# A fused transformer block on Trainium2: the raw attention output is taken from the banks by VectorE, the opening is transposed tile by tile, and 13 filler matmuls are left out

## The chip, the cores and the metric

The kernel runs on all 8 cores of one Trainium2 chip, each with the same program and its own two sequences. The metric is the device time of the slowest core in microseconds. A core has TensorE (PE in the profile, with its weight loads as PEld), VectorE (DVE), ScalarE (ACT), GpSimd (POOL) and SyncE (SP, which here issues DMAs). Each engine works through its own instructions in order; semaphores are the only tie between them. Matmuls write to PSUM, eight banks of 128 partitions by 512 float32; VectorE and ScalarE take results out of the banks.

## The reference

`x` is 16 sequences of 256 tokens and 128 channels, float32. All the rest is weights. Cut to what is computed:

```
def pattention(x, K, V):                       # "attention over parameters"
    a = softmax(128**-0.5 * x @ K.T)
    return a @ V

def attn(x):                                   # x is already a layer norm of the input
    h = layer_norm(x)
    k, q, v = pattention(h, kK, kV), pattention(h, qK, qV), pattention(h, vK, vV)   # 128 rows each
    o = causal_sdpa(heads(q), heads(k), heads(v))                                   # 16 heads of 8
    x = pattention(o, pK, pV) + x
    return pattention(layer_norm(x), fK, fV) + x                                    # 512 rows

def ffn(x):                                    # ternary weights, scale mean(|W|)
    return relu(x @ quantize(W1).T + b1) @ quantize(W2).T + b2

x = x + layernorm(attn(layernorm(x)))
x = x + layernorm(ffn(layernorm(x)))
```

## The kernel before

Each core has two sequences, A and B, each of two tiles (t = 0, 1) of 128 tokens. The work of a sequence goes through these stages:

- **Opening and projections.** VectorE makes statistics and centres the input (`h_ln`), TensorE transposes it (`qkv_ln_T`), ScalarE copies it out (`qkv_lnT`, to `hT`), and one matmul per tile against 384 columns gives the logits of q, k and v (`qkv_logits`, L881). VectorE takes maxima (`qkv_max`) and forms the bias (`qkv_bias`, which needs the reciprocal standard deviation from GpSimd, `qkv_rstd`), ScalarE exponentiates (`qkv_exp`), VectorE normalises (`qk_prob`), TensorE transposes the probabilities (`k_prob_T`, `q_prob_T`, `v_prob_T`) and multiplies by V (`k`, L895; `q`; `v`). Each result of k and q is split into a high and a low part, which DMAs carry into "strips" (`stack_high` on ScalarE's queue, `stack_low` on SP's).
- **Attention.** It is done in units of the causal triangle. For unit u of `ROW_QUADS`, `row` computes scores with the queries in the partitions, after `row_mask_first` has laid the mask in the bank, and VectorE takes their maxima, four per unit (`attn_max`, L700). The maxima are transposed (`max_T`), copied by ScalarE and carried by SP (`move_max`) into a row of the strips, so that the transposed scores (`col_mask_first`, `col`, L992) come with the maximum subtracted. ScalarE exponentiates them (`attn_exp`), and `pv` (L1013) multiplies by V with an added column of ones, into the bank `out0` or `out1`. That raw output is copied to SBUF by `attn_out`, transposed by `att_T`, and divided by its row sums (`proj_o` on VectorE).
- **Tail**, per tile: output projection (`o_T`, `proj_logits`, `proj_max`, `proj_exp`, `proj_prob_T`, `proj_out`, `proj_y`), the mix, which is the second pattention against 512 rows (`mix_...`), then the layer norm (`z_norm`, `z_T`) and the feed-forward part (`up`, `ffn_relu`, `down`, `ffn_stats`, `ffn_ln`), with the quantised weights that GpSimd makes (`quantize`, after `weight_sums` and `weight_threshold`). `store` sends each tile out.

The order of the work is written out for each engine: a list of pieces that `in_order` issues one after the other. A piece waits on named steps of other engines (`wait_ge` on a `Track`). The banks are shared out by the list `USES`, in the order of TensorE's work: `await_bank` finds the user before in the same bank and waits for the engine that empties it. So when a copy moves to another engine, the wait of the next user of the bank moves with it:

```
elif name in ("out0", "out1"):
    pe.wait_ge(*owner.act_pv.at(name))
```

Fillers are matmuls of `ones` by `ones` whose result nobody reads: `warm` (L847, `WARM` = 10 of them, in two records each), `fill_opening` (L851) and `fill(name, 2)` (L857), which waits for a bank of its own. The opening of a sequence is one piece for both tiles: `qkv_ln_T` (L873) waits for the second tile's `ln1` and puts both transposes into bank a, and one ScalarE copy of 256 columns takes them out. The loads stand on SP's queue in the order x of A, KT, the fK part of pfKT, W, the two b, V, pfV, and last the pK part of pfKT in eight small DMAs (`load_pK`, L318).

## Time and profile before

| | |
|---|---|
| median of 3 runs | 73.44 us (73.34 to 73.97) |
| the profiled execution, time | 73.42 us |
| its span on the slowest core (core 3) | 71.6 us |
| spans of the 8 cores | 70.0 to 71.6 us |
| TensorE busy | 65.2 us (91%), 668 records |
| VectorE busy | 51.1 us (71%), 165 |
| ScalarE busy | 43.7 us (61%), 126 |
| GpSimd busy | 30.1 us (42%), 56 |
| DMA | 3.89 MB, mean 54 GB/s |

The span runs from the first to the last instruction of one core; the time of the execution holds about 1.8 us more around it. Busy time counts an instruction from start to end. Matmuls overlap each other, so a TensorE that is shown busy is not one at its peak. A float32 matmul of the kind used here stands as two records, a transpose as one. Rows of a timeline can merge instructions ("x2"). The granted clock is that which the throttle grants; records of equal shape that take twice as long stand beside a granted clock of 1.00 in this trace.

### The profile page before, as it was taken

What the parts mean: (1) busy time and instruction counts of PE and PEld (TensorE: products, weight loads), DVE (VectorE), ACT (ScalarE), POOL (GpSimd) and SP (SyncE); (2) the same over time, 40 slices, a digit from 0 to 9 for tenths busy, and PEclk for the clock granted to TensorE, in tenths of its full rate; (3) what the DMA queues carried; (4) which work ended last, traced back from release to release, by engine and by line L of the source; (5) the groups of instructions that cost most, each with busy time, mean ns of one, the idle gap of its engine ahead of it and who ended that gap; (6) DMA issues with size and microseconds to landing.
All of it is one profiled execution on the core that took longest, in us unless ns stands there. A gap on an engine that the chain in (4) does not pass through costs nothing.

```text
span 71.6 us, 1899 instructions; the slowest of 8 cores (70.0 to 71.6 us)
## 1 busy us (share of the span) xinstructions
PE 65.2 (91%) x668; PEld 49.7 (69%) x668; DVE 51.1 (71%) x165; ACT 43.7 (61%) x126; POOL 30.1 (42%) x56
## 2 busy tenths in 40 slices
PE   4999996999999999989999999999889899999910
PEld 4999575867655546737678865958647689899900
DVE  4890499693799997993945516847999998764660
ACT  3942299995304089498639999765745785539100
POOL 5879799100000000000000599999994263343230
PEclk9999999999999999999999999999999999999999
DMA  0979920029066000000000000000000000001021
GB/s 4 249 152 258 293 93 14 0 88 344 21 226 212 10 0 0 14 0 0 0 14 5 0 5 0 9 0 0 0 0 0 0 9 0 0 0 35 6 71 39
DMA packets 3481, 3.89 MB, mean 54 GB/s; under 512 B 464, under 2 KB 2832, under 8 KB 3472
## 3 DMA queue, kind: packets, MB, share of 16 engines
q1 hardware_dynamic: 2784, 3.12, 14.4%
q10 hardware_dynamic: 688, 0.66, 2.8%
q8 instruction: 5, 0.08, 0.4%
q14 instruction: 4, 0.03, 0.2%
HBM read 1.90 MB, written 0.26 MB: 30 GB/s over the span
## 4 chain that ended last, share of the span: by engine, by line
PE 71%; DVE 18%; issue 3%; ACT 2%; POOLq 1%; POOL 1%; DVEq 0%
DVE a_nmax L700 8%; PE bank_d L847 6%; PE bank_a L1013 4%; PE bank_c L1061 4%; PE bank_b L840 3%; PE bank_a L840 3%; PE bank_d L1077 3%; PE bank_c L1013 3%; PE bank_c L840 2%; PE bank_d L851 2%; PE bank_b L963 2%; PE bank_a L980 2%; PE bank_b L1095 2%; DVE q_nmax L647 2%; PE bank_a L895 2%
## 5 line engine op out<-in xcount | busy, mean ns | idle before, releaser
L441 POOL TENSOR_TENSOR p_rstd<-p_mv,power 128x1 f32<-128x1 f32 x4 | 2.2, 562 | 27.4 <-DVE p_mv L739 27.4
L700 DVE TENSOR_REDUCE a_nmax<-bank_b 128x2 f32<-128x512 f32 (+1 forms) x8 | 5.5, 686 | 1.7 <-PE bank_d L963 1.7
L539 ACT ACTIVATE probs<-bank_c 128x512 f32<-128x512 f32 x7 | 4.0, 601 | 2.8 <-PE bank_d L992 2.8
L847 PE MATMUL bank_d<-ones 128*128 128x128 f32 x20 | 4.6, 429 | 1.0 <-DVE ones L613 1.0
L847 PEld LDWEIGHTS bank_d<-ones 128*128 128x128 f32 x20 | 4.3, 331 | 1.0 <-DVE ones L613 1.0
L539 ACT ACTIVATE probs<-bank_a 128x512 f32<-128x512 f32 x6 | 3.5, 600 | 1.1 <-PE bank_b L992 0.8
L539 ACT ACTIVATE probs<-bank_d 128x512 f32<-128x512 f32 x7 | 4.1, 607 | 0.0
L700 DVE TENSOR_REDUCE a_nmax<-bank_d 128x2 f32<-128x512 f32 (+1 forms) x6 | 4.1, 683 | 0.0
L992 PE MATMUL bank_d<-strips 32*128 32x128 f32 x28 | 4.1, 286 | 0.0
L451 POOL TENSOR_TENSOR z_rstd<-z_mv,power 128x1 f32<-128x1 f32 x4 | 2.2, 542 | 4.5 <-DVE z_mv L788 4.5
L431 POOL TENSOR_SCALAR W_neg<-W_sb,W_nthr 128x512 f32<-128x512 f32 x2 | 4.0, 2009 | 0.0
L433 POOL TENSOR_SCALAR W_pos<-W_sb,W_thr 128x512 f32<-128x512 f32 x2 | 4.0, 1999 | 0.0
L456 POOL TENSOR_TENSOR u_rstd<-u_mv,power 128x1 f32<-128x1 f32 x4 | 2.1, 544 | 3.7 <-DVE u_mv L798 3.7
L992 PE MATMUL bank_c<-strips 32*128 32x128 f32 x28 | 3.7, 287 | 0.0
L992 PE MATMUL bank_a<-strips 32*128 32x128 f32 x24 | 3.5, 285 | 0.0
L700 DVE TENSOR_REDUCE a_nmax<-bank_a 128x2 f32<-128x512 f32 (+1 forms) x5 | 3.4, 683 | 0.0
L700 DVE TENSOR_REDUCE a_nmax<-bank_c 128x2 f32<-128x512 f32 (+1 forms) x5 | 3.4, 682 | 0.0
L963 PE MATMUL bank_b<-strips 32*128 32x256 f32 (+1 forms) x20 | 3.3, 310 | 0.0
L963 PE MATMUL bank_d<-strips 32*128 32x128 f32 (+1 forms) x16 | 3.3, 306 | 0.0
L992 PEld LDWEIGHTS bank_d<-strips 32*128 32x128 f32 x28 | 3.2, 184 | 0.1
L1013 PE MATMUL bank_a<-probs,v_head 128*32 128x128 f32 x96 | 3.2, 276 | 0.0
L992 PEld LDWEIGHTS bank_a<-strips 32*128 32x128 f32 x24 | 2.7, 184 | 0.6 <-issue 0.5
(283 smaller groups left out, 230.3 us busy)
## 6 DMA issues: line engine op xcount, KB each, us to landing
strips<-kq_parts SPq DMA_DIRECT2D x4, 256.0 KB, 3.3
W_sb<-in_W SPq DMA_DIRECT2D x1, 512.0 KB, 6.7
strips<-kq_parts ACTq DMA_DIRECT2D x2, 256.0 KB, 2.5
pfV_sb<-in_pfV SPq DMA_DIRECT2D x1, 320.0 KB, 6.4
pfKT_sb<-in_pfKT SPq DMA_DIRECT2D x1, 256.0 KB, 5.6
out<-x_out SPq DMA_DIRECT2D x4, 64.0 KB, 1.6
KT_sb<-in_KT SPq DMA_DIRECT2D x1, 192.0 KB, 3.4
V_sb<-in_V SPq DMA_DIRECT2D x1, 192.0 KB, 6.0
```

Source lines behind the costliest of these rows:

```text
L431: nc.gpsimd.tensor_scalar(W_neg[:, i, :], W_sb[:, i, :], W_nthr[:, i:i + 1], 1.0, ALU.is_lt, ALU.mult)\
L433: nc.gpsimd.tensor_scalar(W_pos[:, i, :], W_sb[:, i, :], W_thr[:, i:i + 1], 1.0, ALU.is_gt, ALU.mult)\
L441: nc.gpsimd.tensor_tensor(s.p_rstd[:, t:t + 1], s.p_mv[:, t, 1:2], power[:, 0:1], ALU.pow)\
L451: nc.gpsimd.tensor_tensor(s.z_rstd[:, t:t + 1], s.z_mv[:, t, 1:2], power[:, 0:1], ALU.pow)\
L539: nc.scalar.activation(dst, bank_of(s, f"col{u}", g)[:].rearrange("p (a b) -> p a b", a=G), ACT.Exp)\
L700: nc.vector.tensor_reduce(s.a_nmax[:, t, g, js[0]:js[-1] + 1], bank_of(s, f"row{u}", g)[:].rearrange("p (a b) -> p a b", a=len(js)), axis= ...
L840: last = nc.tensor.transpose(bank_[:, i * P:(i + 1) * P], src, ident[:])
L847: mm(A.d[:, 0:P], ones[:], ones[:], start=True, stop=True)
L963: last = mm(bank_of(s, f"row{u}", g)[:, n * keys:(n + 1) * keys], strip[:, 1, t * P:(t + 1) * P], strip[:, 0, 0:keys], start=False, stop=j ...
L992: last = mm(bank_of(s, f"col{u}", g)[:, j * P:(j + 1) * P], strip[:, 0, keys * P:(keys + 1) * P], strip[:, 1, t * P:(t + 1) * P], start=j ...
L1013: last = mm(bank_of(s, f"out{t}")[32 * g:32 * g + 32, half * P:(half + 1) * P], v_rows[:, keys, at:at + 32], probs, start=(j, keys) == (0, ...
L1061: mm(tail_bank(s, t, "mix_logits")[:], s.fT[:, tile(t)], fKT_centred[:], start=True, stop=True)\
```

## The change

- The copy `attn_out` leaves ScalarE for VectorE; the track `act_pv` becomes `dve_pv`, and the waits of `att_T` and of the bank's next user follow it. VectorE does it for A0 between the maxima of B's units 0 and 1, for A1 after `proj_max` of A0, for B0 after `proj_y` of A0, for B1 after `mix_bias` of A0.
- The opening is done by tile: `qkv_ln_T` and `qkv_lnT` take t, each tile's transpose goes to its own bank (b or c, the bank of its logits), and `qkv_logits` waits for its own tile's copy.
- Fillers: `WARM` 10 to 8; `fill_opening` 8 to 5; `fill6`, `fill7`, `fill3`, `fill2` (two matmuls each) are gone, `fill4` stays and `fill0` stands after A's first row unit. That is 13 matmuls less.
- SP's loads: W goes ahead of the fK part, the eight pK loads go ahead of V, the two b loads go last.
- GpSimd: B's `qkv_rstd` goes ahead of the clearing of A's `v_head`; that clearing comes after both `x1_rstd` and a `keep_x1`; the first `quantize` goes ahead of `proj_rstd` of A0.
- The lists of ScalarE, VectorE and TensorE and the list of banks are written anew, with pieces moved by a few places: `weight_sums` on ScalarE from after `max_T` of A1 to before `proj_exp` of A0, `k_low` and `q_low` of A behind B's first `qk_prob`, `z_norm` of A0 ahead of `mix_max` of B1, `proj_out` of B1 behind the first `mix_prob_T` of A1, `z_T` and the first `up` of A0 ahead of `mix_out` of B0 and of B1's `mix_prob_T`, `down` of B0 ahead of `up` of B1.

```diff
-            s.pe_qkv = track("pe_qkv", ["ln_T", "logits0", "logits1"])
+            s.pe_qkv = track("pe_qkv", ["ln_T0", "ln_T1", "logits0", "logits1"])
-            s.act_ln = track("act_ln", ["lnT"])
+            s.act_ln = track("act_ln", ["lnT0", "lnT1"])
-            s.act_pv = track("act_pv", ["out0", "out1"])
+            s.dve_pv = track("dve_pv", ["out0", "out1"])
-        WARM = 10
+        WARM = 8
 # SP
-                (load_x, A), (load, KT_sb[:], KT, K_loaded),
-                (load, pfKT_sb[:, NP:NP + NF], pfKT[:, NP:NP + NF], f_loaded),
-                (load, W_sb[:].rearrange("p a c -> p (a c)"), W, W_loaded), (load, b1_sb[:], b[:, 0:FC], b_loaded),
-                (load, b2_sb[:], b[:, FC:FC + C], b_loaded), (load, V_sb[:].rearrange("p a c -> p (a c)"), V, V_loaded),
-                (load, pfV_sb[:].rearrange("p a c -> p (a c)"), pfV, pf_loaded), (load_pK,)])
+                (load_x, A), (load, KT_sb[:], KT, K_loaded), (load, W_sb[:].rearrange("p a c -> p (a c)"), W, W_loaded),
+                (load, pfKT_sb[:, NP:NP + NF], pfKT[:, NP:NP + NF], f_loaded), (load_pK,),
+                (load, V_sb[:].rearrange("p a c -> p (a c)"), V, V_loaded),
+                (load, pfV_sb[:].rearrange("p a c -> p (a c)"), pfV, pf_loaded), (load, b1_sb[:], b[:, 0:FC], b_loaded),
+                (load, b2_sb[:], b[:, FC:FC + C], b_loaded)])
 # GpSimd
-                (qkv_rstd, A), (clear_v, A), (qkv_rstd, B), (x1_rstd, A), (x1_rstd, B), (clear_v, B), (keep_x1, B, 0),
-                (keep_x1, B, 1), (make_centring,), (keep_x1, A, 0), (proj_rstd, A, 0), (keep_x1, A, 1), (quantize, 0),
-                (proj_rstd, A, 1), (quantize, 1), (mix_rstd, A, 0), (proj_rstd, B, 0), (proj_rstd, B, 1),
+                (qkv_rstd, A), (qkv_rstd, B), (x1_rstd, B), (x1_rstd, A), (keep_x1, A, 0), (clear_v, A),
+                (make_centring,), (keep_x1, A, 1), (clear_v, B), (quantize, 0), (keep_x1, B, 0), (proj_rstd, A, 0),
+                (keep_x1, B, 1), (proj_rstd, A, 1), (quantize, 1), (mix_rstd, A, 0), (proj_rstd, B, 0),
 # ScalarE
-            def qkv_lnT(s):
-                act.wait_ge(*s.pe_qkv.at("ln_T"))
-                copy(s.hT[:], s.a[:, 0:T], scale=SCALE).then_inc(*s.act_ln.done("lnT"))
+            def qkv_lnT(s, t):
+                act.wait_ge(*s.pe_qkv.at(f"ln_T{t}"))
+                copy(s.hT[:, t * P:(t + 1) * P], (s.b, s.c)[t][:, 0:P], scale=SCALE)\
+                    .then_inc(*s.act_ln.done(f"lnT{t}"))
-            def attn_out(s, t):
-                act.wait_ge(*s.pe_pv.at(("pv0", "pv2")[t]))
-                copy(s.oT_raw[:, :, t * P:(t + 1) * P], bank_of(s, f"out{t}")[:, 0:T].rearrange("p (a b) -> p a b", a=2))\
-                    .then_inc(*s.act_pv.done(f"out{t}"))
 # VectorE
+            def attn_out(s, t):
+                dve.wait_ge(*s.pe_pv.at(("pv0", "pv2")[t]))
+                nc.vector.tensor_copy(s.oT_raw[:, :, t * P:(t + 1) * P],
+                                      bank_of(s, f"out{t}")[:, 0:T].rearrange("p (a b) -> p a b", a=2))\
+                    .then_inc(*s.dve_pv.done(f"out{t}"))
+                (q_low, B), (attn_max, A, 0), (attn_max, A, 1), (attn_max, A, 2), (attn_max, B, 0), (attn_out, A, 0),
+                (attn_max, B, 1), (proj_o, A, 0), (attn_max, B, 2), (proj_max, A, 0), (attn_out, A, 1),
+                (proj_rsum, A, 0), (proj_prob_T, A, 0), (proj_o, A, 1), (weight_threshold,), (proj_y, A, 0),
+                (attn_out, B, 0), (proj_max, A, 1), (proj_o, B, 0), (proj_rsum, A, 1), (proj_prob_T, A, 1),
 # TensorE
-            def qkv_ln_T(s):
+            def qkv_ln_T(s, t):
                 pe.wait_ge(*pool_prep.at("ident"))
-                pe.wait_ge(*s.dve_ln.at("ln1"))
-                transposes(s.a, [s.h_ln[:, t, :] for t in range(NT)]).then_inc(*s.pe_qkv.done("ln_T"))
+                pe.wait_ge(*s.dve_ln.at(f"ln{t}"))
+                nc.tensor.transpose((s.b, s.c)[t][:, 0:P], s.h_ln[:, t, :], ident[:])\
+                    .then_inc(*s.pe_qkv.done(f"ln_T{t}"))
-                (warm,), (qkv_ln_T, A), (fill_opening, A), (fill_opening, A), (fill_opening, A), (qkv_logits, A, 0),
-                (qkv_ln_T, B), (qkv_logits, A, 1), (qkv_logits, B, 0), (qkv_logits, B, 1), (fill_opening, A),
-                (fill_opening, A), (fill_opening, A), (fill_opening, A), (k_prob_T, A), (fill_opening, A),
+                (warm,), (qkv_ln_T, A, 0), (qkv_ln_T, A, 1), (qkv_logits, A, 0), (qkv_ln_T, B, 0), (qkv_ln_T, B, 1),
+                (qkv_logits, A, 1), (qkv_logits, B, 0), (fill_opening, A), (fill_opening, A), (fill_opening, A),
+                (fill_opening, A), (qkv_logits, B, 1), (k_prob_T, A), (fill_opening, A), (q_prob_T, A), (v_prob_T, A),
...
```

## Rows read from the trace of the kernel before

**Rows 1.** span (us) and granted clock of cores.

```profile
core 3: 71.6 us, clock 1.000
core 4: 70.0 us, clock 0.992
```

**Rows 2.** stages: start:end, length, busy us by engine, clock, DMA, GB/s.

```profile
8.92:16.00 7.08, 6.50 (x40) 4.77 (x39) 6.19 (x24) 6.87 (x28) 3.66 (x9) 1.00 0.12 45
19.46:32.20 12.74, 12.24 (x145) 7.15 (x144) 12.18 (x22) 6.59 (x16) 0.00 (x0) 1.00 0.19 66
32.00:50.00 18.00, 17.98 (x292) 13.33 (x292) 10.24 (x35) 14.16 (x38) 9.67 (x8) 1.00 0.01 3
50.00:57.30 7.30, 6.44 (x42) 4.71 (x41) 6.90 (x30) 4.46 (x14) 4.94 (x7) 1.00 0.00 0
57.30:67.70 10.40, 10.40 (x89) 9.88 (x88) 7.37 (x31) 6.16 (x24) 4.05 (x8) 1.00 0.03 9
```

**Rows 3.** chain of waits, opening: start us, us, what.

```profile
1.04 4.64 PE bank_d L847 x20
...
6.11 1.20 PE bank_d L851 x6
7.31 0.66 PE bank_b L881 x2
...
14.29 0.45 PE bank_b L857 x4
```

**Rows 4.** timeline: start us, us, engine, line, operation, [idle <-releaser].

```profile
6.14 0.38 ACT L473 ACTIVATE hT<-bank_a 128x256 f32<-128x256 f32 x1 [1.69 <-PE bank_a L840]
```

**Rows 5.** timeline at the second v_head memset; last row core 4.

```profile
10.29 0.95 POOL L401 MEMSET v_head<- 128x1024 f32 x1
10.32 0.94 DVE L654 TENSOR_SCALAR q_bias<-q_nmax,q_rstd 128x3 f32<-128x3 f32 x1
...
11.73 0.44 PE L840 MATMUL bank_a<-ident,q_prob 128*128 128x128 f32 x2 [0.58 <-DVE q_prob L666]
...
9.65 0.66 DVE L666 TENSOR_SCALAR q_prob<-q_exp,q_rsum 128x128 f32<-128x128 f32 x3
```

**Rows 6.** a group by line (busy, mean ns); timeline, TensorE.

```profile
L675 DVE COPY vT_prob<-bank_b 128x256 f32<-128x256 f32 x2 | 0.8, 424 | 0.5 <-PE bank_b L840 0.5
...
31.11 0.59 PE L980 MATMUL bank_a<-col_mask,ident_bf 128*128 128x512 bf16 x2 [0.19 <-DVE a_nmax L700]
```

**Rows 7.** timelines of ScalarE and VectorE.

```profile
36.51 0.37 ACT L557 ACTIVATE p_exp<-bank_c,p_nmax 128x128 f32<-128x128 f32 x1 [1.10 <-DVE p_nmax L717]
...
38.77 0.29 DVE L711 TENSOR_TENSOR o_ln<-bank_c,o_rsum 128x128 f32<-128x128 f32 x1
```

**Rows 8.** timelines of GpSimd and VectorE, first quantisation.

```profile
41.17 2.01 POOL L431 TENSOR_SCALAR W_neg<-W_sb,W_nthr 128x512 f32<-128x512 f32 x1
...
46.51 0.58 POOL L441 TENSOR_TENSOR p_rstd<-p_mv,power 128x1 f32<-128x1 f32 x1
...
45.38 0.21 DVE L750 TENSOR_SCALAR m_bias<-m_nmax,p_rstd 128x1 f32<-128x1 f32 x1
```

**Rows 9.** timeline of GpSimd in the mix.

```profile
54.80 0.54 POOL L451 TENSOR_TENSOR z_rstd<-z_mv,power 128x1 f32<-128x1 f32 x1 [0.86 <-DVE z_mv L788]
```

**Rows 10.** SP's timeline; DMA issues (us to landing); V's first reader.

```profile
3.51 0.43 SPq L309 DMA_DIRECT2D V_sb<-in_V  x1
...
4.46 5.52 SPq L318 DMA_DIRECT2D pfKT_sb<-in_pfKT  x8
...
KT_sb<-in_KT SPq DMA_DIRECT2D x1, 192.0 KB, 3.4
V_sb<-in_V SPq DMA_DIRECT2D x1, 192.0 KB, 6.0
...
12.71 0.30 PEld L895 LDWEIGHTS bank_a<-qkT_prob,V_sb 128*128 128x128 f32 x2
```

**Rows 11.** one line: ns min/median/max, first and last start us.

```profile
L851 PE MATMUL bank_d<-ones x16: 273/275/421, 5.9 to 12.1; 128*128 128x128 f32 x16
```

More of the change, by code:

```diff
@@ L262, in build_block @@
-                (A, "o_T:0", (6,)), (B, "col0", (1, 7, 2, 0)), (A, "logits:0", (6,)), (B, "max_T1", (3,)),
-                (A, "prob_T:0", (5,)), (A, "att_T:1", (6,)), (A, "fill3", (3,)), (A, "out:0", (4,)), (A, "sums", (5,)),
-                (A, "o_T:1", (1,)), (B, "col1", (3, 7, 6, 2)), (B, "out0", (0,)), (B, "col2", (4, 5, 1, 3)),
-                (A, "logits:1", (7,)), (A, "ln_T:0", (6,)), (B, "att_T:0", (2,)), (A, "prob_T:1", (0,)),
-                (A, "mix_logits:0", (6,)), (B, "o_T:0", (7,)), (A, "out:1", (4,)), (B, "out1", (2,)),
@@ new lines, in build_block @@
+                (A, "logits:0", (0,)), (B, "max_T1", (1,)), (A, "prob_T:0", (7,)), (A, "att_T:1", (0,)),
+                (A, "sums", (1,)), (A, "out:0", (5,)), (A, "o_T:1", (7,)), (B, "col1", (6, 4, 0, 1)), (B, "out0", (3,)),
+                (B, "col2", (2, 5, 7, 6)), (A, "logits:1", (4,)), (B, "att_T:0", (3,)), (A, "ln_T:0", (0,)),
+                (A, "prob_T:1", (1,)), (B, "o_T:0", (4,)), (A, "mix_logits:0", (3,)), (A, "out:1", (0,)),
+                (B, "out1", (2,)), (A, "ln_T:1", (1,)), (B, "logits:0", (5,)), (B, "att_T:1", (7,)),
@@ new lines, in build_block @@
+                (A, "mix_logits:1", (6,)), (B, "o_T:1", (4,)), (B, "prob_T:0", (0,)), (A, "mix_prob_T0:0", (3,)),
+                (A, "mix_prob_T1:0", (2,)), (B, "logits:1", (1,)), (B, "out:0", (5,)), (A, "mix_out:0", (7,)),
+                (B, "prob_T:1", (4,)), (B, "ln_T:0", (0,)), (A, "mix_prob_T0:1", (3,)), (B, "out:1", (2,)),
+                (B, "mix_logits:0", (1,)), (A, "mix_prob_T1:1", (5,)), (B, "ln_T:1", (4,)), (A, "mix_out:1", (6,)),
+                (B, "mix_logits:1", (0,)), (B, "mix_prob_T0:0", (7,)), (B, "mix_prob_T1:0", (3,)), (A, "z_T:0", (2,)),
@@ L1022, in att_T @@
             def att_T(s, t):
-                pe.wait_ge(*s.act_pv.at(f"out{t}"))
+                pe.wait_ge(*s.dve_pv.at(f"out{t}"))
                 await_bank(s, f"att_T:{t}")
@@ L1119, in _ @@
-                (row, A, 0), (row_mask_first, A, 1), (row, A, 1), (centre_keys,), (fill, "fill7", 2), (max_T, A, 0),
-                (row_mask_first, A, 2), (fill, "fill6", 2), (row, A, 2), (col_mask_first, A, 0), (col, A, 0),
-                (row_mask_first, B, 0), (row, B, 0), (max_T, A, 1), (row_mask_first, B, 1), (pv, A, 0), (row, B, 1),
-                (col, A, 1), (att_T, A, 0), (col_mask_first, A, 2), (col, A, 2), (row_mask_first, B, 2), (row, B, 2),
-                (pv, A, 1), (max_T, B, 0), (o_T, A, 0), (col_mask_first, B, 0), (proj_logits, A, 0), (pv, A, 2),
```

121 lines of the change are left out of this document (57 added, 64 removed).

## The prediction

> **What bounds the kernel now.** I first read the spans of the cores, then the busy times of five stages, then the chain of waits, and at last the timeline around each edit. Core 4, with the same program, takes 1.6 us less than the slowest core [rows 1]. The stages show a bound that changes hands [rows 2]. From 8.92 to 16 us ScalarE is busy 6.87 of 7.08 us (the exponentials and copies of the three projections). From 19.46 to 32.2 VectorE is busy 12.18 of 12.74 us (the row maxima). From 32 to 50, and again from 57.3 to 67.7, TensorE has no gap. Between these two, from 50 to 57.3, TensorE idles 7.30 - 6.44 = 0.86 us and VectorE is nearly full. So the new place of the copy matters only in the second stage, fillers only where a useful matmul stands behind them, and the opening shifts everything after it, as core 4 shows.
>
> **The opening, by tile.** The chain begins with 20 warm-up matmul records in 4.64 us, then two transposes until 6.11, then three fillers (6 records) for 1.20 us, then the first logits at 7.31 [rows 3]. ScalarE had the transposed input ready at 6.14 + 0.38 = 6.52 [rows 4], so 0.79 us of the wait for the fillers is bought by nothing. After the change there are 16 warm-up records (4.64 x 16/20 = 3.71, to 4.75), both transposes (0.43, to 5.18), a copy of one tile (half of 0.38, with its latency about 0.3), and the logits start near 5.48. Records of that time run at half pace: a filler record takes 0.20 to 0.23 us in rows 3 against 0.11 later (4 records in 0.45 us, also rows 3), which is 1.2 against 2.4 GHz, though the granted clock is shown as 1.00 throughout [rows 2]. The logits pair, 0.66 us at full pace, then takes about 1.32 and ends at 6.80 instead of 7.97: the first exponential, with which the ScalarE stage opens at 8.92 [rows 2], comes 1.1 us earlier.
>
> Not all of that arrives. In the kernel before, the clearing of B's v_head on GpSimd (10.29, 0.95 us) overlaps small VectorE operations, and these end only with it: a bias of only 128x3 elements takes 0.94, and the q_prob operations follow at once; the transposes of q_prob start at 11.73, 0.49 us after the memset ends [rows 5]. Core 4 had its three q_prob operations done in 0.66 us from 9.65, ahead of that memset, and it keeps its 1.6 us to the end [rows 1, 5]. After the change GpSimd computes B's rstd first, and clears A's v_head after both rstd pairs and one product: one memset less in front (about 1.2 us), a product of 0.4 more, so it starts near 10.29 - 1.2 + 0.4 = 9.5 and ends near 10.45. VectorE is then just at the same operations. The transposes follow at 10.45 + 0.49 = 10.94, against 11.73: a gain of 0.79. The Trainium skill (SBUF — State Buffer, "Who interferes with whom") states that VectorE in its two-port modes and GpSimd share a port pair as an exclusive lock, the later one blocking fully; by that rule this edit moves a memset that was under idle VectorE time onto its busiest time, and the trace's 0.94 us agrees. Without the lock the gain would be the full 1.1. I take -0.75, with ends 0 (the clock, below) and -1.5 (core 4).
>
> **VectorE takes the raw output.** The four copies leave ScalarE and become VectorE copies out of the banks. The same shape and source stands in the trace as the copy of vT_prob, 424 ns [rows 6]. Copy A0 stands between the maxima of B's unit 0 and unit 1, in the VectorE-bound stage. Behind it are eight maxima, and TensorE waits for those: the column masks of A's unit 2 begin at 31.11 after an idle wait on a maximum [rows 6]. The bank of the fourth group of A's unit 1 columns is also released by this copy, and the transposes of the raw output wait for B's first unit 1 maximum as before; both come the same 0.4 later. So +0.40. The other three copies fall in 32 to 50 us, where VectorE is busy 10.24 of 18 us [rows 2]: nothing, and what they free on ScalarE (14.16 of 18 busy) shortens nothing while TensorE has no gap. Ends: 0 (a gap before B's first maximum absorbs it) and +1.7 (all four at 0.42 on the path).
>
> **Fillers.** 13 filler matmuls go: two of warm-up and three of the opening are in the sum above, the rest stand in gaps. Fill7 and fill6 stand ahead of the maxima's transpose and of row A2; VectorE works without a pause there, so the end of a maximum still decides. Fill3 (0.45 us) stands before an output that waits for a VectorE copy, and the next transpose waits for the o_ln operation that ends at 38.77 + 0.29 = 39.06 whatever the fillers do [rows 7]. The last fill is behind all results. Sum: 0, at most -0.4 if the trace hides a wait. The sums of the weights' magnitudes move on ScalarE from an earlier idle time to the gap before the first proj_exp, 1.10 us long [rows 7], which two passes over 512 columns just fill: 0, and up to 1.1 us for the reader of that exponential if the gap has closed.
>
> **GpSimd's queue.** The first quantisation now stands before the rstd of A0. From its start at 41.17 to the next rstd at 46.51 it takes 5.34 us [rows 8]. The threshold comes about 1.1 us earlier and everything another 0.35, so it ends near 45.1 and the rstd near 45.7, minus the product moved ahead; the reader is the bias at 45.38, now near 45.0 [rows 8]. VectorE's queue holds A1's output in front of it. A delay of up to 0.5 us falls on a VectorE with room; 0. In return the second quantisation ends about 1.5 us sooner, and the rstd of B0 and A0's second rstd no longer wait for it.
>
> **The mix.** Of the 0.86 us idle between 50 and 57.3, the change puts work into the gaps: A1's first two probability transposes go ahead of B1's projection output, which waits, and the z transpose and first up product of A0 go ahead of waits for probability copies. z itself cannot come before its rstd at 54.80 + 0.54 [rows 9]. I take half, -0.45; ends 0 and -0.86. The order of the last products only permutes 10.40 us of TensorE work; the last output now follows the last up product directly, whose relu could cost up to +0.3.
>
> **Sum.** -0.75 + 0.40 - 0.45 = -0.80 us. The profiled execution took 73.42 us (span 71.6 and 1.8 around it), 0.02 below the median of the runs. 73.42 - 0.80 = 72.6 us.
>
> **Rivals.** (1) V comes late: the one that ends slower. The eight small loads of pK, 5.52 us of issue, now stand ahead of V. Two loads take 4.46 - 3.51 = 0.95 to issue, so pK starts at 2.56 and V is issued at 8.08 instead of 3.51 [rows 10]. V landed 6.0 us after issue in heavy traffic; KT, of equal size, 3.4 us. So V lands between 11.5 and 14.1; the first product with V, at 12.71 before [rows 10], would start at 11.96. It decides if landing takes over 3.9 us. For 3.4 speaks that the traffic of the loads has nearly gone by 8 us. At 6.0 the stage starts 2.1 late: 74.7 us.
> (2) The clock rises later with fewer warm-up matmuls. TensorE had worked from 1.04 to near 7 when core 3's filler records went from 421 to 275 ns, with only the two transposes between [rows 3, 11]. After the change the time before the rise holds transposes and a wait. If the rise comes some 3 us later, logits and fillers at double time reach the q_prob transposes at about 11.65, and the opening gives nothing: 73.4. The skill (TensorE: Matmul & The Clock Gate, "Part 4: PE-mode transpose") says that transposes do not count as activity for the clock, which speaks for this rival; no row here tests it.
> (3) VectorE becomes the bound wherever a copy stands: +1.7 in place of +0.4, 73.9. Against it stand its idle times after 32 us.
> (4) The freed ScalarE and early rstd let the mix close all its idle time, and the memset is missed as on core 4: 71.7.
>
> **How the numbers follow.** The forecast has 0.50, of which 0.38 lies under 72.7; rival 4 has 0.12, rival 2 0.16, rival 3 0.10, rival 1 0.12. One per cent (0.73 us) is about what this kernel's measurement tells from no change. Faster (under 72.7): 0.38 + 0.12 = 0.50. Slower (over 74.2): rival 1 and 0.01 of rivals 2 and 3, 0.13. Within: 0.37. The range 71.7 to 74.0 leaves out rival 1 and a few hundredths more.
>
> **What would show it.** In the profile after: first logits near 5.5, first exponential near 7.8, q_prob transposes near 10.9 with a v_head memset ending just before; the first product with V waiting for no load; B's unit 1 maxima 0.4 later relative to its unit 0; TensorE idle in the mix nearer 0.4; span near 70.8. It is wrong if filler and logits records stay at 421 ns well past 7 us, if a product with V waits for a DMA, or if the 32 to 50 stage gains gaps.

## The result: 74.6 us, slower than before and outside the range

The changed kernel takes 74.61 us (median of 4 runs, 74.34 to 74.67) against 73.41 us for the kernel before on the same chip. The ratio is 1.014, with a 95% interval of 1.010 to 1.019. The forecast was 72.6 us in a range of 71.7 to 74.0. The profiled execution took 74.57 us, with a span of 72.8 us on its slowest core. (Ratios and counts of executions leave out those in which a slower state of the chip held some cores at a granted clock under 0.97; b2_opening, below, has one left and so no ratio.)

The first view is the spans of the cores. Before, seven of eight lay between 71.2 and 71.6 us and one came early [rows 1]. Now there are two groups:

```profile
core 0: 72.6 us, clock 0.992
core 1: 70.8 us, clock 0.997
core 2: 72.8 us, clock 0.994
core 3: 72.8 us, clock 0.990
core 4: 71.1 us, clock 1.000
core 5: 71.0 us, clock 0.995
core 6: 70.8 us, clock 0.994
core 7: 72.6 us, clock 0.989
```

Four cores have the span that was forecast (70.8) or nearly so; the other four are 1.5 to 2.0 us longer, and the slowest sets the time. In the other three executions the longer spans (72.5 to 72.9) fell on cores 1 and 5, on core 7 alone, and on cores 0 and 5, so it is no property of a core. Both groups of cores run the same program, so the timelines of core 3 and core 5 can be laid side by side. The columns are start us, us, engine, line, operation, count. TensorE on core 3:

```profile
4.99 0.45 PE L877 MATMUL bank_b<-ident,h_ln 128*128 128x128 f32 x1 [0.17 <-DVE h_ln L769]
5.23 0.42 PE L877 MATMUL bank_c<-ident,h_ln 128*128 128x128 f32 x1
5.89 1.62 PE L883 MATMUL bank_b<-KT_sb,hT 128*128 128x384 f32 x2 [0.24 <-ACT hT L472]
7.30 0.42 PE L877 MATMUL bank_b<-ident,h_ln 128*128 128x128 f32 x1
7.73 1.49 PE L883 MATMUL bank_c<-KT_sb,hT 128*128 128x384 f32 x2
9.01 1.21 PE L883 MATMUL bank_b<-KT_sb,hT 128*128 128x384 f32 x2
...
12.77 0.44 PE L841 MATMUL bank_a<-ident,q_prob 128*128 128x128 f32 x2 [1.00 <-DVE q_prob L660]
```

And on core 5:

```profile
5.89 0.88 PE L883 MATMUL bank_b<-KT_sb,hT 128*128 128x384 f32 x2 [0.30 <-ACT hT L472]
6.61 0.27 PE L877 MATMUL bank_b<-ident,h_ln 128*128 128x128 f32 x1
6.83 0.81 PE L883 MATMUL bank_c<-KT_sb,hT 128*128 128x384 f32 x2
...
10.82 0.44 PE L841 MATMUL bank_a<-ident,q_prob 128*128 128x128 f32 x2 [1.00 <-DVE q_prob L660]
```

Both start the first logits at 5.89. On core 3 every record of TensorE then takes 1.6 to 1.8 times the time of its like on core 5 (0.42 against 0.27 us for a transpose, 1.49 against 0.81 for the second logits pair) until the third logits pair, which starts at 9.01. The two levels are 1.2 and 2.4 GHz, and the view of busy times by stretch has this row for core 3, in which the granted clock (the field after the five busy times) stands at 1.00 all the same:

```profile
5.80:10.30 4.50, 4.41 (x11) 2.69 (x12) 2.02 (x7) 1.64 (x7) 3.75 (x9) 1.00 0.63 180
```

Below, "the rise" is the moment from which TensorE's records have their short durations, and a core is called late when it keeps the long ones through its first two logits pairs, as core 3 does.

The q_prob transposes come at 12.77 us on core 3, 1.04 later than before [rows 5], and at 10.82 on core 5, where the forecast had 10.94. From there on the two cores do the same in the same time. The next table cuts the time at four landmarks of the timelines. Each stretch is a difference on one core, all in us; "maximum" stands for the operations of `attn_max`, the first taken at its start and the last at its end:

| stretch | before, core 3 | after, core 3 | after, core 1 | forecast of the difference |
|---|---|---|---|---|
| start to q_prob transposes | 11.73 | 12.77 | 10.82 | -0.75 |
| to the first maximum | 7.73 | 7.59 | 7.56 | 0 |
| first to last maximum | 16.79 | 17.10 | 17.11 | +0.40 |
| last maximum to end of x_out | 33.30 | 33.28 | 33.30 | -0.45 |
| end of x_out | 69.55 | 70.74 | 68.79 | |

The sum on core 3 is 1.04 - 0.14 + 0.31 - 0.02 = 1.19 us, the whole of the loss. The opening is the loss; the rest of the change costs 0.15. The last two of these stretches repeat within 0.15 us between the cores of every trace, so the experiments below are read by them where the total is too coarse. The one before them repeats only on the cores that come late to the q_prob transposes; a core that comes early (9.96 in c3_zlate, below) can take 8.38 us for it.

### The profile page after: what moved, and what is told of

It is laid out like the page before. It is cut to its first block, busy times and chain, and to the rows that moved or that the text cites. A ratio compares the mean times of both kernels' runs of the same rounds, so it can differ in the third digit from the quotient of the medians.

```text
span 72.8 us, 1853 instructions; the slowest of 8 cores (70.8 to 72.8 us)
## 1 busy us (share of the span) xinstructions
PE 64.4 (88%) x642; PEld 46.6 (64%) x642; DVE 53.6 (74%) x169; ACT 42.5 (58%) x124; POOL 30.1 (41%) x56
## 4 chain that ended last, share of the span: by engine, by line
PE 44%; DVE 32%; ACT 8%; issue 7%; DMA 4%; POOLq 1%; POOL 1%; DVEq 0%
DVE a_nmax L694 12%; DMA x_in<-in_x 4%; ACT probs L539 4%; PE bank_b L1015 3%; PE bank_c L1015 3%; PE bank_b L883 2%; DVE q_bias L648 2%; ACT q_exp L509 2%; PE bank_c L883 2%; PE bank_d L841 2%; PE bank_c L994 2%; PE bank_c L982 2%; DVE v_head L686 2%; DVE m_nmax L743 2%; PE bank_d L1015 1%
## 5 line engine op out<-in xcount | busy, mean ns | idle before, releaser
L509 ACT ACTIVATE q_exp<-bank_c,q_bias,q_rstd 128x128 f32<-128x128 f32 x6 | 2.7, 455 | 1.2 <-DVE q_bias L648 1.2
L694 DVE TENSOR_REDUCE a_nmax<-bank_b 128x2 f32<-128x512 f32 (+1 forms) x5 | 3.4, 679 | 0.0
L965 PE MATMUL bank_d<-strips 32*128 32x256 f32 (+1 forms) x20 | 3.3, 310 | 0.0
L994 PE MATMUL bank_b<-strips 32*128 32x128 f32 x20 | 3.3, 283 | 0.0
L1015 PE MATMUL bank_b<-probs,v_head 128*32 128x128 f32 x96 | 3.2, 276 | 0.1
L994 PEld LDWEIGHTS bank_c<-strips 32*128 32x128 f32 x32 | 2.9, 184 | 0.7 <-issue 0.2
L539 ACT ACTIVATE probs<-bank_b 128x512 f32<-128x512 f32 x5 | 3.1, 617 | 0.3 <-PE bank_a L994 0.3
L883 PE MATMUL bank_b<-KT_sb,hT 128*128 128x384 f32 x4 | 2.8, 811 | 0.2 <-ACT hT L472 0.2
L509 ACT ACTIVATE q_exp<-bank_b,q_bias,q_rstd 128x128 f32<-128x128 f32 x6 | 2.7, 456 | 0.5 <-DVE q_bias L648 0.5
L994 PEld LDWEIGHTS bank_b<-strips 32*128 32x128 f32 x20 | 2.6, 185 | 0.5 <-issue 0.4
```

What stands on the lines that cost most here:

```text
L509: nc.scalar.activation(s.q_exp[:, t, i, :], (s.b, s.c)[t][:, i * NP:(i + 1) * NP], ACT.Exp, bias=s.q_bias[:, t, i:i + 1], scale=s.q_rstd[: ...
L539: nc.scalar.activation(dst, bank_of(s, f"col{u}", g)[:].rearrange("p (a b) -> p a b", a=G), ACT.Exp)\
L694: nc.vector.tensor_reduce(s.a_nmax[:, t, g, js[0]:js[-1] + 1], bank_of(s, f"row{u}", g)[:].rearrange("p (a b) -> p a b", a=len(js)), axis= ...
L883: mm((s.b, s.c)[t][:, 0:3 * NP], s.hT[:, t * P:(t + 1) * P], KT_sb[:], start=True, stop=True)\
L965: last = mm(bank_of(s, f"row{u}", g)[:, n * keys:(n + 1) * keys], strip[:, 1, t * P:(t + 1) * P], strip[:, 0, 0:keys], start=False, stop=j ...
L994: last = mm(bank_of(s, f"col{u}", g)[:, j * P:(j + 1) * P], strip[:, 0, keys * P:(keys + 1) * P], strip[:, 1, t * P:(t + 1) * P], start=j ...
```

## The experiments

**b1_fewer: the kernel before with nothing but the fewer fillers.**

```diff
-        WARM = 10
+        WARM = 8
-                (warm,), (qkv_ln_T, A), (fill_opening, A), (fill_opening, A), (fill_opening, A), (qkv_logits, A, 0),
+                (warm,), (qkv_ln_T, A), (qkv_logits, A, 0),
```

> The kernel before with the fillers of the opening's start alone taken out: 8 warm-up matmuls for 10, and no fillers between A's transposes and its logits. Theory C: on some cores the logits run at half pace to 9 us or later, two groups of spans appear, the slowest core at 72 to 73, time 73.8 to 74.8. Without C the first logits come 1.5 us earlier and the time is equal or down to 72.9.

Measured: 74.72 us (ratio 1.018, 1.016 to 1.020), spans of 70.9 to 71.3 on five cores and 72.8 on three. The timeline of TensorE on core 3 shows the same half pace:

```profile
6.22 1.62 PE L881 MATMUL bank_b<-KT_sb,hT 128*128 128x384 f32 x2 [0.56 <-ACT hT L473]
8.05 1.49 PE L881 MATMUL bank_c<-KT_sb,hT 128*128 128x384 f32 x2
...
12.99 0.44 PE L840 MATMUL bank_a<-ident,q_prob 128*128 128x128 f32 x2 [1.15 <-DVE q_prob L666]
```

The missing fillers alone, with the old opening, old copies and old orders, cost as much as the whole change. In its four executions, three, four, five and four of the eight cores had spans of 72.8 to 73.0.

**a1_filler: the changed kernel with one filler back**, between A's transposes and the first logits.

```diff
-                (warm,), (qkv_ln_T, A, 0), (qkv_ln_T, A, 1), (qkv_logits, A, 0),
+                (warm,), (qkv_ln_T, A, 0), (qkv_ln_T, A, 1), (fill_opening, A), (qkv_logits, A, 0),
```

> The changed kernel with one opening filler put back, between A's two transposes and its first logits, where TensorE idles from 5.65 to 5.89 us on the slow cores; it costs at most 0.4 us of TensorE at half pace. Theory C (the pace of TensorE doubles late on four of the eight cores, because the opening keeps it less busy): the logits of every core reach the full pace by about 7 us, the q_prob transposes start at 10.8 to 11.3 on all cores, the slowest span falls from 72.8 to about 71.1, time near 72.8 (ratio to before about 0.99). Theory M (the slow cores are slow because v_head memsets on GpSimd block VectorE): q_prob transposes stay at 12.5 to 12.8 on some cores, time near 74.5. Theory D (the loss is in the copy on VectorE, in the attention stage): time unchanged near 74.6, or 0.2 worse.

Measured: 73.06 us, ratio 0.995 (0.994 to 0.997), one group of cores (70.6 to 71.3 on seven, 69.6 on one). Core 7, the slowest:

```profile
5.44 0.63 PE L852 MATMUL bank_d<-ones 128*128 128x128 f32 x2
5.89 1.30 PE L883 MATMUL bank_b<-KT_sb,hT 128*128 128x384 f32 x2
7.03 0.27 PE L877 MATMUL bank_b<-ident,h_ln 128*128 128x128 f32 x1
```

The filler stands where TensorE waited 0.24 us for ScalarE's copy on core 3 of the changed kernel. The logits start at 5.89 as without it, and TensorE reaches full pace within the first pair: it takes 1.30 instead of 1.62, and the next transpose 0.27. Each kernel taken against the kernel before beside it, one matmul is worth 1.5 us (74.61 - 73.41 against 73.06 - 73.37).

**a7_warm10: the changed kernel with WARM = 10** and no filler behind the transposes.

> The changed kernel with 10 warm-up matmuls in place of 8 and no filler behind the transposes. The two more warm-up matmuls end at about 5.7 us on cores at half pace, after h_ln is there, so the transposes wait up to 0.7 us. Theory C in the form that any TensorE work before the first logits will do: all cores reach full pace by about 7 us, slowest first logits near 6.6, time 73.0 to 73.4. In the form that the wait between transposes and logits must be filled: two groups of spans stay, time above 74.

Measured: 73.11 us, ratio 0.996 (0.994 to 0.998), one group. More warm-up ahead of the transposes does what the filler behind them does, although it ran on to 5.68 us on core 3 and its logits began at 6.35. TensorE's wait of 0.24 us between transposes and logits was still there on that core, so it is not this wait by itself that keeps the pace low.

**e1_transposes: a transpose in the filler's place.** The filler is replaced by a third transpose with a result that nobody reads.

```diff
+            def fill_T(s):
+                nc.tensor.transpose(s.d[:, T:T + P], s.h_ln[:, 1, :], ident[:])
-                (warm,), (qkv_ln_T, A, 0), (qkv_ln_T, A, 1), (qkv_logits, A, 0),
+                (warm,), (qkv_ln_T, A, 0), (qkv_ln_T, A, 1), (fill_T, A), (qkv_logits, A, 0),
```

> The changed kernel with one more transpose of A's second tile (its result is not used) between A's transposes and the first logits, in the place where a1_filler has its filler matmul (2 records). Theory S (the clock's rise wants matmul work, and a transpose is not counted, as the Trainium skill says in TensorE: Matmul & The Clock Gate, Part 4: PE-mode transpose): the extra transpose does what no filler does, some cores keep logits of 1.2 to 1.6 us a pair until 9.3 us or later, q_prob transposes at 12.7 to 13.0 there, spans of 72.6 to 73.2, total 74.6 as the changed kernel. Theory T (any work of TensorE in the gap does it): one group of cores, full pace by 7.3 us, q_prob transposes at 11.2 at the latest, total 73.1 as a1_filler.

Measured: 73.02 us, ratio 0.995 (0.994 to 0.997), one group, 69.9 to 71.3. The core with the longest first pair is core 6:

```profile
5.44 0.42 PE L855 MATMUL bank_d<-ident,h_ln 128*128 128x128 f32 x1
5.89 1.53 PE L886 MATMUL bank_b<-KT_sb,hT 128*128 128x384 f32 x2
7.26 0.27 PE L880 MATMUL bank_b<-ident,h_ln 128*128 128x128 f32 x1
```

The transpose served as well as the filler. The prediction's rival 2 was argued with the view that transposes are no activity for the clock; the effect was real, but this reason for it is not borne out.

The Trainium skill (TensorE: Matmul & The Clock Gate, "Part 4: PE-mode transpose") says that the full clock does not engage for them. Here the measurement decides (73.02 us and spans up to 71.3, against 74.61 us and spans up to 72.9 without it), for one float32 transpose with matmuls before and behind.

**a4_filler_memset: a1_filler with GpSimd's clearings moved**, A's back to the place right behind A's rstd, B's behind all but the last `keep_x1`.

```diff
-                (qkv_rstd, A), (qkv_rstd, B), (x1_rstd, B), (x1_rstd, A), (keep_x1, A, 0), (clear_v, A),
-                (make_centring,), (keep_x1, A, 1), (clear_v, B), (quantize, 0), (keep_x1, B, 0), (proj_rstd, A, 0),
+                (qkv_rstd, A), (clear_v, A), (qkv_rstd, B), (x1_rstd, B), (x1_rstd, A), (keep_x1, A, 0),
+                (make_centring,), (keep_x1, A, 1), (keep_x1, B, 0), (clear_v, B), (quantize, 0), (proj_rstd, A, 0),
```

> The variant with the filler, and with A's v_head cleared on GpSimd right after A's rstd as in the kernel before, and B's cleared behind all four keep_x1 pieces. Theory M as a second cost on every core: small VectorE operations no longer end with a memset, the q_prob transposes start near 10.2 instead of 10.8, 0.5 us faster than the filler alone, near 72.3. If B's later rstd, 1.2 us later than in the changed kernel, takes the place of the memset: no gain, near 72.8.

> a4_filler_memset once more, in five rounds beside the kernel before and beside f1_clear_between: 72.8 us, ratio 0.992 with a narrower interval, the best version so far. If it comes at 73.0 or more, its lead over a1_filler (73.06) was chance.

Measured: 72.81 us, ratio 0.992 (0.988 to 0.995); once more, 72.68 us, ratio 0.992 (0.990 to 0.993). It is faster than both kernels, and 0.25 us or more ahead of a1_filler; c3_zlate, b3_opening_memset and f1_clear_between, below, are level with it. One of its nine executions took 74.96 us, with core 0 at 73.2 us and the others at 71.0 or less, at granted clocks near 1; the ratio leaves it out. That is the pattern of a late core, with the filler in place; the section on the prediction comes back to it. In a1_filler, core 7, the clearing of A meets the biases and products of q_prob:

```profile
9.70 0.95 POOL L400 MEMSET v_head<- 128x1024 f32 x1
9.76 0.98 DVE L648 TENSOR_SCALAR q_bias<-q_nmax,q_rstd 128x3 f32<-128x3 f32 x1
10.22 1.14 DVE L660 TENSOR_SCALAR q_prob<-q_exp,q_rsum 128x128 f32<-128x128 f32 x3
11.22 0.44 PE L841 MATMUL bank_a<-ident,q_prob 128*128 128x128 f32 x2 [0.98 <-DVE q_prob L660]
```

In a4_filler_memset the same rows, on core 2, whose first logits pair was even slower (1.53 us), read:

```profile
9.99 0.22 DVE L648 TENSOR_SCALAR q_bias<-q_nmax,q_rstd 128x3 f32<-128x3 f32 x1
10.45 0.70 DVE L660 TENSOR_SCALAR q_prob<-q_exp,q_rsum 128x128 f32<-128x128 f32 x3
10.96 0.44 PE L841 MATMUL bank_a<-ident,q_prob 128*128 128x128 f32 x2 [0.49 <-DVE q_prob L660]
11.71 1.24 DVE L648 TENSOR_SCALAR q_bias<-q_nmax,q_rstd 128x3 f32<-128x3 f32 x1
11.97 0.95 POOL L400 MEMSET v_head<- 128x1024 f32 x1
```

A bias of 384 numbers takes 0.22 us alone and 0.98 or 1.24 beside a clearing, and both times it ends with it (10.74 and 10.65, 12.95 and 12.92). By the exclusive lock of the Trainium skill (SBUF — State Buffer, "Who interferes with whom") the one of the two that comes second stands until the other is done. The ends of the rows agree, and so does the order in the first fence; in the second the bias is shown to start 0.26 us ahead of the clearing and is held all the same, so the order of the recorded starts does not tell which one waits.

**e2_warm10_memset and f1_clear_between: what else the opening holds.**

> The changed kernel with 10 warm-up steps, no filler behind the transposes (a7_warm10), and the order of GpSimd's clearings as in a4_filler_memset. a7 had its slower cores' warm-up until 5.68 us, 0.4 past the place where the transposes could start, logits from 6.01 to 6.35, and its q_prob transposes at 11.2 behind the collision with the clearing. Theory L (the clearing decides): q_prob transposes at 10.9 to 11.0 on the slowest core, spans up to 70.9, total 72.8 as a4_filler_memset. If the clearing were no part of it: 11.2, total 73.1 as a7_warm10.

> a4_filler_memset, with GpSimd's clearing of A's v_head moved by one place, behind B's rstd. In a4, c3, b3 and e2 that clearing starts at 5.90 us under VectorE's h_ln of B, which then takes 1.31 us instead of 0.48 and ends with it, so that B's second transpose waits until 7.08 (5.62 1.31 h_ln; 5.90 0.95 clearing; 7.08 transpose, in e2) and q_prob transposes come at 10.74 on every core with an early full pace. Behind B's rstd it would start near 7.1, under maxima and a bias. If it no longer holds anything: B's transposes at 6.5 to 6.8 on those cores and q_prob transposes at 10.3 to 10.5; the slowest cores (first logits pair of 1.5 us, 10.96 in a4) set the total, so 72.6 to 72.8. If it holds the first bias instead (8.13 in a4): first exponential up to 0.3 later, q_prob transposes at 11.0 to 11.2, total 73.0.

e2 (a7_warm10 with the clearings of a4): 72.90 us, ratio 0.994 (0.992 to 0.996), q_prob transposes at 11.07 at the latest. f1 (a4 with A's clearing behind B's rstd): 72.83 us, ratio 0.992 (0.990 to 0.994), which leaves out an execution of 74.90 with one core at 73.1 and the others at 70.9 or less, at granted clocks near 1. In e2, core 0, the early clearing holds the centring of B, and the second transpose waits for it:

```profile
5.62 1.31 DVE L769 TENSOR_SCALAR h_ln<-x_in,q_mv 128x128 f32<-128x128 f32 x2
5.90 0.95 POOL L400 MEMSET v_head<- 128x1024 f32 x1
7.08 0.30 PE L877 MATMUL bank_c<-ident,h_ln 128*128 128x128 f32 x1 [0.34 <-POOL v_head L402]
```

(The last row puts the wait down to a GpSimd instruction that ended just before it. In the program this transpose waits for the centring, which ended at 6.93, and for nothing of the clearing.)

In f1 the centring takes 0.48 again, but the clearing, now at 7.08, falls on the first bias, and the first exponential comes at 8.02 to 8.13 us on all eight cores, early rise or late. Its q_prob transposes stand at 10.59 to 10.79, against 10.74 to 10.76 on five of the eight cores in a4_again. The expected 10.3 to 10.5 was missed. Neither of the two places is free.

**a2_memset and b2_opening, b3_opening_memset: the parts in the other surroundings.** a2 is the changed kernel with the clearings moved but no filler; b2 is the kernel before with the by-tile opening, 8 warm-up steps and one filler; b3 is b2 with B's clearing moved behind A's first `keep_x1`.

> The changed kernel with nothing put back on TensorE, and only GpSimd's clearing of v_head moved (A's right behind A's rstd, B's behind the four keep_x1 pieces). The clock stays late on some cores. In the changed kernel their small VectorE operations met two memsets (9.67 and 11.39 us) and the q_prob transposes started at 12.5 to 12.8. Half pace alone puts the last of the logits ahead of them at 11.8 or so, so if the memsets are the rest of the loss, the transposes start at 11.8 to 12.1 and the time is near 73.8 (ratio 1.004). If the memsets do not matter, 74.6 again (ratio 1.016).

> The kernel before with the opening of the filler variant alone: by tile, 8 warm-up matmuls, one filler between A's transposes and logits; copies on ScalarE, all lists and loads otherwise as before. The filler variant started its q_prob transposes at 11.2 where the kernel before did at 11.7, and took 0.15 us more than the kernel before from there to the end. If the opening is all that gains: 0.5 us and a little faster than before, 72.8. But here B's v_head is cleared at 10.3 to 11.2, and if this memset ends the small VectorE operations whatever comes before, nothing is gained: 73.3.

> The kernel before with the by-tile opening, 8 warm-up steps and one filler ahead of the first logits (that is b2_opening, whose cores came at 69.4 to 71.3 us), and B's v_head cleared behind A's first keep_x1, out of the way of VectorE's q_prob operations. Theory L (GpSimd's clearing holds VectorE's small operations): q_prob transposes at 10.9 us or earlier on every core, spans 69.5 to 70.8, total 72.3 to 72.7, with the maxima to the end as in before. Theory no-L: 11.4 on the slower cores as in b2_opening, spans up to 71.3, total 73.1.

a2: 74.95, 74.79, 75.03 and 72.72 us. In the trace (the first of them) seven cores have spans of 69.8 to 70.9, and core 0, whose logits stayed at half pace until past 10 us, has 73.2; in the execution of 72.72 no core was late. So moving the clearings does not remove the late rise. The expected 11.8 to 12.1 for the late core's q_prob transposes was missed: they start at 13.15, later than the 12.77 of the changed kernel, and B's clearing, now at 11.77, falls onto that core's bias (1.27 us) and products. How much of a late core's loss is half pace and how much such collisions is therefore not separated. b2: spans 69.4 to 71.3 in the trace, q_prob transposes at 11.40 on core 0. b3: 72.79 us, ratio 0.992 (0.989 to 0.994), q_prob transposes at 10.70 to 10.76 on six cores and earlier on two. So the kernel before, with its own ScalarE copies and its own middle and tail, reaches the same time as a4 once it has the opening, one filler and a better placed clearing. In these runs, what the change can gain lies ahead of 11 us.

**a5_filler_copy_on_act: a1_filler with the raw output copied by ScalarE again.** `attn_out` goes back to ScalarE's list, at the places that the old list had, as far as the new one has them.

> The same with the raw output copied by ScalarE again, at the places it had in the kernel before. It prices the move of the copy. The prediction had 0.40 us for it, in the stage of the maxima, and nothing after it: then this is 0.4 us faster than the variant with the filler alone, near 72.4. If the copy is hidden, both are equal. If ScalarE was the tighter engine after 32 us, this is slower by 0.3 to 0.8.

Measured: 73.33 us, ratio 0.999 (0.998 to 1.000), 0.27 slower than a1_filler. By stretches (core 0 of each): first to last maximum 16.79 against 17.11; last maximum to first mix logits 7.68 against 7.28; from there to x_out 26.21 against 26.00. The VectorE copy costs 0.32 in the maxima stage and, within the new lists, gives back 0.61 behind it. The row of the copy in the changed kernel, core 3, between two maxima:

```profile
29.98 0.68 DVE L694 TENSOR_REDUCE a_nmax<-bank_c 128x4 f32<-128x512 f32 x1
30.57 0.41 DVE L700 COPY oT_raw<-bank_b 128x256 f32<-128x256 f32 x1
30.91 0.68 DVE L694 TENSOR_REDUCE a_nmax<-bank_d 128x2 f32<-128x512 f32 x1
```

The maxima start 0.60 apart; with the copy between them it is 30.91 - 29.98 = 0.93, so 0.33 more, not the 0.42 that the copy is shown with. It overlaps its neighbours.

**c1_znorm and c3_zlate: the early z in the mix.** Both start from a4. c1 moves VectorE's `z_norm` of A0 back behind `mix_rsum` of B0, and leaves TensorE's order new; c3 moves z back on VectorE, ScalarE and TensorE.

```diff
-                (z_norm, A, 0), (mix_max, B, 1), (mix_centre, A, 1), (mix_bias, B, 1), (mix_rsum, B, 0), (mix_ln, A, 1),
+                (mix_max, B, 1), (mix_centre, A, 1), (mix_bias, B, 1), (mix_rsum, B, 0), (z_norm, A, 0), (mix_ln, A, 1),
```

> The variant with filler and moved memsets, with VectorE's z_norm of A0 back behind mix_max, mix_bias of B1, as in the kernel before. In the mix VectorE is busy 7.06 of 7.50 us in the filler variant's trace and stands on the chain from 50.75 to 56.3. If VectorE's order is what the reorder of the mix lost, this gains 0.2 to 0.3 (72.5). If TensorE's early z transpose matters more, it loses as much (73.1).

> a4_filler_memset, with the early z of A's first tile undone on all three engines (VectorE's z_norm behind bias B1 and rsum B0, ScalarE's zT behind the exponential of B1, TensorE's z transpose behind mix_out B0 and its up products behind the probability transposes of B1). c1_znorm undid VectorE's part alone: first mix logits to x_out 26.6 us against 26.1 in a4 and 26.03 in before. Theory M (the early z was worth something on TensorE, as the term of the mix had it): 26.5 or more, total about 73.2. Theory N (the stage is bound by VectorE's and TensorE's sum of work, the order of z buys nothing; c1 lost only because TensorE's queue stood still at a z that came late): 26.0 to 26.1 as in before, total 72.8.

c1: 73.34 us, ratio 0.999 (0.997 to 1.001), first mix logits to x_out 26.62 on core 0. c3: 72.78 us, ratio 0.992 (0.990 to 0.995), 26.05 to 26.18, as in a4 (25.99 to 26.10) and before (26.03 on core 3). TensorE's wait in c1, core 0:

```profile
55.68 0.33 DVE L622 TENSOR_SCALAR z_ln<-x,z_mv,z_rstd 128x128 f32<-128x128 f32 x1
56.06 0.33 PE L841 MATMUL bank_c<-ident,z_ln 128*128 128x128 f32 x1 [1.30 <-DVE z_ln L622]
```

With z early everywhere or late everywhere the time is the same; only a list of TensorE that runs ahead of VectorE's costs some 0.55. A reordering undone on one engine is therefore no test of it: c1 alone would have shown the early z as a gain of half a microsecond, which it is not.

**c2_tail: the first down product of B back behind B's up products**, from a4.

```diff
-                (up, B, 0, 1), (down, A, 1), (z_T, B, 1), (down, B, 0), (up, B, 1, 0), (up, B, 1, 1), (down, B, 1)])
+                (up, B, 0, 1), (down, A, 1), (z_T, B, 1), (up, B, 1, 0), (up, B, 1, 1), (down, B, 0), (down, B, 1)])
```

> a4_filler_memset, with the first down product of B moved back behind the up products of B's second tile, as in the kernel before. The prediction said that the new place lets the last down product follow the last up product and its relu directly, up to +0.3 us. From the end of the last mix_out product to the last x_out operation the traces have 9.59 us in before and 9.70 in a4. If the relu is exposed: 9.59 or less here, and a total 0.1 us under a4's (72.7). If the last up product was never waited for: 9.70 and no change (72.8).

Measured: 73.34 us, ratio 1.000 (0.998 to 1.001); from the last mix_out product to x_out 10.33 us, against 9.70 in a4 and 9.59 before. Both expectations missed. TensorE's idle time at the relu (first row, a4, core 1) is gone, but now the up products follow the z transpose at once and wait for ScalarE to copy it (second row, c2, core 1; the copy runs from 63.62 to 63.90), and two down products stand at the end:

```profile
65.78 0.97 PEld L1111 LDWEIGHTS bank_a<-W_q,hidden 128*128 128x128 f32 x8 [0.30 <-ACT hidden L577]
```

```profile
63.99 0.68 PE L1097 MATMUL bank_b<-zT,W_q 128*128 128x128 f32 x4 [0.41 <-issue]
```

The relu term was rightly seen at up to +0.3 (0.30 idle, and the stretch 0.11 longer than before), but the down product in its new place also covers a copy of 0.28 us and its latencies. Of the 0.63 us that c2 loses against a4 (core 1 of each), 0.27 lies before the end of TensorE's last product and 0.36 behind it, where VectorE has the layer norms of both tiles left.

**d1_fillers: three of the four removed pairs back**, from a4 (`fill7`, `fill6`, `fill3`).

> a4_filler_memset, with three of the removed pairs of fillers put back (ahead of A's first maxima transpose, ahead of A's third row logits, ahead of A's first projection output). The prediction costed their removal at 0, at most -0.4. If 0: the same total as a4 (72.8), first maximum to last maximum 17.1 us as in a4, and the end of the maxima to the first mix logits 7.28. If they stood on the path: 17.5 in the one interval or 7.7 in the other, total 73.2.

Measured: 73.44 us, ratio 1.001 (0.999 to 1.003); first to last maximum 17.64 to 17.70 against 17.11. `fill6` had been given a bank that ScalarE's centring of the keys frees, and waited for it (core 4):

```profile
22.14 0.71 PE L858 MATMUL bank_a<-ones 128*128 128x128 f32 x4 [0.19 <-ACT fKT_centred L472]
22.79 0.38 PE L965 MATMUL bank_d<-strips 32*128 32x256 f32 x1
```

In a4 (core 0, whose first maximum starts within 0.01 us of this one) those row scores start at 21.87. How much of the 0.55 is the fillers' own time and how much that bank was not separated. In the kernel before the same two fillers were hidden, since its maxima stage is 16.79 us long with them.

## Why the prediction was wrong, by its own steps

- **The opening, -0.75: measured +1.04 on core 3.** This is the step that failed. It was summed as if full pace would begin behind the first logits pair, with fewer fillers as with more. That rise came late on four cores of eight, and the time is that of the slowest. On the cores with an early rise its numbers held: logits from 5.49 to 5.89 (forecast 5.48), first exponential from 7.41 on core 1 to 7.84 on core 4 (7.8), q_prob transposes at 10.82 to 11.08 (10.94) with a clearing that ends just before, and spans of 70.8 to 71.1 (70.8). On core 4 the sum held as it was made (logits at 5.49, a pair of 1.38 us against 1.32). On cores 5 and 6 it held by luck: the transposes waited for `h_ln` until 4.99 instead of starting at 4.75, so the logits came 0.35 to 0.41 late, and the pair took 0.88 instead of 1.32.
- **Rival 2, the late rise, had a chance of 0.16 and a price of 73.4.** The mechanism was the right one and both numbers were too small. It was priced to cancel the gain, with q_prob transposes at 11.65; they came at 12.77. b1_fewer shows that the late rise costs 1.3 us against the kernel before even where there is no gain to cancel. Half pace did not end with the first logits pair: two pairs, two transposes and part of a third pair ran at it. Small VectorE operations then fell onto GpSimd's clearings as well; core 3 of the changed kernel meets both of them:

```profile
9.67 0.95 POOL L400 MEMSET v_head<- 128x1024 f32 x1
9.92 0.72 DVE L648 TENSOR_SCALAR q_bias<-q_nmax,q_rstd 128x3 f32<-128x3 f32 x1
...
11.13 1.24 DVE L648 TENSOR_SCALAR q_bias<-q_nmax,q_rstd 128x3 f32<-128x3 f32 x1
...
11.39 0.95 POOL L400 MEMSET v_head<- 128x1024 f32 x1
11.86 1.05 DVE L660 TENSOR_SCALAR q_prob<-q_exp,q_rsum 128x128 f32<-128x128 f32 x3
```

- **"0.79 us of the wait for the fillers is bought by nothing"** was the sentence behind it. The fillers, together with the two warm-up steps, bought the early rise: without both it came late (b1), and either one filler (a1) or the two steps (a7) brings it back nearly always. The prediction read that the filler records went from 421 to 275 ns just there [rows 11], and took it for a moment in time instead of something that the fillers had brought about.
- **VectorE's copy, +0.40: +0.32 in its stage**, as described. That the other three cost nothing fits: the stretch behind the last maximum kept its length. What was missed is that ScalarE copies in the new lists would cost 0.61 later (a5), so within these lists VectorE's copy is a gain of 0.27 in the total.
- **The clearing on GpSimd:** its collision was foreseen and well placed (10.45 for its end; 9.67 + 0.95 = 10.62 on core 5). Better places for the two clearings are worth 0.25 us or more (a4 against a1).
- **Fillers in the middle, 0:** to the first maximum -0.14, the rest within the stage's term. Right against the kernel before; d1 shows that in the new order they would not have been free.
- **The mix, -0.45: measured 0** (last maximum to x_out 33.28 to 33.38 against 33.30). The whole is made of a gain of 0.13 up to the end of the last mix_out product (23.71 before, 23.58 after, core 3) and a loss of 0.11 behind it (9.59 and 9.70). In the stage from 51.2 to 58.5 on core 3 VectorE is busy 6.87 of 7.30 us, as it was before [rows 2]:

```profile
51.20:58.50 7.30, 6.68 (x46) 4.99 (x44) 6.87 (x30) 4.64 (x14) 4.68 (x7) 1.00 0.00 0
```

  TensorE's busy time in it went from 6.44 to 6.68, as forecast in kind, and bought next to nothing. That VectorE, nearly full, hands out the work there fits this, but is argued; what c3 shows is that the early z is worth nothing. The other moved pieces of the mix were not tested one by one.
- **GpSimd's queue, 0, and V:** right. The rstd behind the first quantisation ended at 44.91 us on core 1 (forecast near 45.7), and no stretch behind it lengthened. V was issued at 8.1 us (forecast 8.08) and landed 3.2 us later on core 3 and 2.8 on core 1, under the 3.9 that rival 1 needed; the first product with V starts at 13.81 and 11.82 there and waits for no load. So rival 1 did not come, and neither did rivals 3 and 4. It is near, though: on core 0 of c3_zlate, which had its q_prob transposes at 9.96, V took 3.6 us to land, and TensorE waited 0.69 us for it. A still faster opening would meet this load.

What stays open: why the clock rises on one core before 7 us and on another only past 9 in the same execution. With 8 warm-up steps and two transposes (after, b1, a2), 11 of 12 executions had cores with spans of 72.5 to 73.2, up to five of eight. With one more operation, or two more warm-up steps, no trace has one, but 2 of 90 such executions (one of a4, one of f1) have a single core at 73.1 or 73.2 us and take 74.90 and 74.96 us. No trace was kept of these two, so that they are the same late rise is read from the spans alone. The filler makes the late rise rare; that it excludes it is not shown.

## What to carry to other kernels

A filler's price is not the wait it stands in but the clock it keeps: before taking one out of an opening, ask whether TensorE's records are already at full pace on every core, and compare the cores, not the median, for the time is that of the last one. Where TensorE waits in an opening, a filler that delays nothing is cheap insurance, and a transpose served as well as a matmul here. Where an engine is shown idle beside one that is nearly full, moving work into its gaps may buy nothing, as in this mix; and when a reordering is undone to test it, it has to be undone on all engines at once.

## What was not expected of the hardware

- Half pace of TensorE stood for over 3 us (5.89 to past 9 on core 3) beside a granted clock of 1.00 in the profile; only the durations of equal records (0.42 against 0.27 us for a transpose, 1.62 against 0.88 for a logits pair) show it.
- The rise differs between cores of one execution: the third pair of logits, at 9.01 us, was still partly slow on core 3 (1.21 us), when cores 1, 4, 5 and 6 had reached full pace by about 7. The kernel before shows it too: its 20 warm-up records took 3.93 us on core 4 and 4.64 on core 3. Its first logits start at 5.75 on core 4 and at 7.14 on core 3. So the 1.6 us by which core 4 leads [rows 1] begin with an earlier rise, ahead of the clearing that the prediction read them by.
- A float32 transpose in the gap had the same effect on the rise as a matmul (73.02 against 73.06 us).
- A clearing of 128x1024 float32 on GpSimd (0.95 us) stretched VectorE's bias of 128x3 from 0.22 to 1.24 us and the centring from 0.48 to 1.31.
